# Quantised activations written in float16 as multiples of its smallest number, and x transposed by DMA

**Trace summary.** One profiled execution on the slowest core, in us unless ns is written; L12 is line 12 of the kernel. 1 busy time (PEld: TensorE's weight loads), 2 busy tenths in 40 slices (PEclk: granted clock), 3 DMA queues, 4 the chain that ended last, 5 costly groups with the idle time before them and its releaser, 6 DMA issues.

```text
span 240.8 us, 3020 instructions
## 1 busy us (share of the span) xinstructions
PE 204.7 (85%) x900; PEld 96.0 (40%) x918; DVE 192.2 (80%) x381; ACT 144.3 (60%) x178; POOL 156.3 (65%) x214
## 2 busy tenths in 40 slices
PE   8710219298699979999999999999999999999994
PEld 6200007144234434444444444454444444444441
DVE  0599977978998988999899888769996798877221
ACT  2588969595899952465667313476880176565300
POOL 2995947487772999899279988740398895243300
PEclk9985556979979999999999999999999999999999
DMA  6999998370000061342204563303027305400892
GB/s 240 419 428 422 397 428 346 110 285 1 1 0 0 10 117 51 59 116 65 68 7 81 115 164 102 59 16 73 0 45 175 90 0 131 88 0 3 183 209 87
DMA packets 40832, 31.26 MB, mean 130 GB/s; under 512 B 34416, under 2 KB 34544, under 8 KB 39280
## 3 DMA queue, kind: packets, MB, share of 16 engines
q1 hardware_dynamic: 40672, 30.94, 42.4%
q10 hardware_dynamic: 144, 0.13, 0.3%
HBM read 18.48 MB, written 4.19 MB: 94 GB/s over the span
## 4 chain that ended last, share of the span: by engine, by line
PE 70%; DVE 11%; POOL 8%; issue 4%; DMA 3%; ACT 2%; SPq 0%; DVEq 0%; POOLq 0%
PE pD L972 23%; PE pU L956 21%; PE pG L943 20%; PE pA L921 4%; DMA hid<-in_masks 2%; DVE x L1288 2%; DVE probs L1253 2%; POOL stage_a L495 2%; DMA stage_b<-stage_b 1%; DVE up_w L1403 1%; DVE down_w L1403 1%; PE pA L931 1%; POOL mask_bias L428 1%; POOL attn_bias L420 1%; ACT gate_w L687 1%
## 5 line engine op out<-in xcount | busy, mean ns | idle before, releaser
L729 ACT ACTIVATE hid<-pG,act_g 128x512 f32<-128x512 f32 x64 | 43.6, 685 | 48.6 <-PE pG L943 46.9
L943 PE MATMUL pG<-gate_w,xqT 128*128 128x512 bf16 x250 | 64.7, 387 | 4.7 <-DVE xqT L1333 4.4
L956 PE MATMUL pU<-up_w,xqT 128*128 128x512 bf16 x251 | 63.2, 384 | 0.3
L972 PE MATMUL pD<-down_w,stage_b 128*128 128x512 bf16 x249 | 57.7, 379 | 1.7 <-DMA stage_b<-stage_b 1.4
L1341 DVE TENSOR_TENSOR hid<-pU,hid 128x512 f32<-128x512 f32 x64 | 43.5, 684 | 8.1 <-PE pU L956 7.4
L735 ACT ACTIVATE hid<-hid,round_c,inv 128x1024 f32<-128x1024 f32 x32 | 39.0, 1234 | 15.3 <-DVE inv L1359 15.3
L514 POOL TENSOR_SCALAR stage_b<-hid 128x1024 bf16<-128x1024 f32 x32 | 33.5, 1046 | 12.1 <-ACT hid L735 10.9
L943 PEld LDWEIGHTS pG<-gate_w,xqT 128*128 128x128 bf16 x256 | 25.2, 99 | 39.7 <-issue 9.3
L956 PEld LDWEIGHTS pU<-up_w,xqT 128*128 128x128 bf16 x256 | 25.3, 99 | 31.8 <-issue 1.9
L972 PEld LDWEIGHTS pD<-down_w,stage_b 128*128 128x128 bf16 x256 | 24.9, 98 | 31.8 <-issue 3.0
L502 POOL TENSOR_SCALAR out_scale<-den,act_u,down_k 128x1 f32<-128x1 f32 x16 | 5.9, 369 | 27.0 <-DVE den L1356 27.0
(11 more groups left out here) (96 smaller groups left out, 284.6 us busy)
## 6 DMA issues: line engine op xcount, KB each, us to landing
stage_a<-in_L_ffn_w_gate SPq DMA_DIRECT2D x4, 1024.0 KB, 10.6
stage_b<-in_L_ffn_w_up SPq DMA_DIRECT2D x4, 1024.0 KB, 19.0
stage_a<-in_L_ffn_w_down SPq DMA_DIRECT2D x4, 1024.0 KB, 8.0
stage_b<-in_x SPq DMA_DIRECT2D x2, 1024.0 KB, 6.5
out<-x SPq DMA_DIRECT2D x8, 256.0 KB, 2.4
out<-stage_b SPq DMA_DIRECT2D x8, 256.0 KB, 2.1
ctx_s<-in_ctx SPq DMA_DIRECT2D x4, 256.0 KB, 7.9
x<-in_x SPq DMA_DIRECT2D x2, 512.0 KB, 7.6
```

The costliest lines, as they stand in the source:

```text
L729: act.activation(hid[:, t % NH, n * 512:(n + 1) * 512], pG[c % NG][:, :], ACT.Silu, scale=act_g[:, t:t + 1]).then_inc(silu_done, 1)
L943: ins = pe.matmul(pG[c % NG][:, :], xqT[:, t // TILES % 2, t % TILES, k, :], gate_w[:, n, k, :], start=k == 0, stop=k == KD - 1)
L956: ins = pe.matmul(pU[c % NU][:, :], xqT[:, t // TILES % 2, t % TILES, k, :], up_w[:, n, k, :], start=k == 0, stop=k == KD - 1)
L972: ins = pe.matmul(pD[t % ND][:, :], hidT[:, t % 2, k, :], down_w[:, k // KD, k % KD, :], start=k == 0, stop=k == KI - 1)
```

**Old kernel.**

| what | value |
|---|---|
| time, median of 3 (lowest to highest) | 242.94 us (242.57 to 243.21) |
| profiled execution, its own time | 242.59 us |
| its span | 240.8 us |
| TensorE matmul busy | 204.7 us, 85% |
| VectorE busy | 192.2 us, 80% |
| POOL busy | 156.3 us, 65% |
| ScalarE busy | 144.3 us, 60% |
| TensorE in the chain that ended last | 70% of the span |
| moved by DMA | 31.26 MB |

**Reference program.**

```python
def _quant_weight(w):
    scale = jnp.mean(jnp.abs(w)) + EPS
    wq = jnp.clip(jnp.round(w / scale), -1.0, 1.0)
    return (wq, scale)

def _quant_act(x):
    s = jnp.max(jnp.abs(x), axis=-1, keepdims=True) / 127.0 + EPS
    xq = jnp.clip(jnp.round(x / s), -128.0, 127.0)
    return (xq, s)

def _qlinear(x, w):
    wq, ws = _quant_weight(w)
    xq, xs = _quant_act(x)
    y = jnp.einsum('bsi,oi->bso', xq, wq)
    return y * xs * ws
...
gate = jax.nn.silu(_qlinear(x, w_gate))
up = _qlinear(x, w_up)
return _qlinear(gate * up, w_down)
...
x = x + tanh(g_xattn) * xattn(ctx, ctx, mask_SxS2, mask_BxS2, layernorm(x), Wq, bq, Wk, bk)
x = x + tanh(g_ffn) * ffn(layernorm(x), w_gate, w_up, w_down)
```

**Modification.** ScalarE (tiles 0 and 1) or POOL scales centred x and writes it straight into a new float16 tile xq16, as a multiple of 2^-24; the scales carry the factor 2^24, and no constant is added. The hidden values are treated the same way by ScalarE, and `hidden_16` is gone with its semaphores. xqT, the hidden tiles and the ternary weights are float16. TensorE transposes x for pairs 0 and 1 only; for pairs 2 to 7 SyncE's queue transposes each tile by DMA, so `copy_xT` stays for pairs 0 and 1. POOL has two small steps fewer in `std2` and one fewer in `up_scales`; VectorE has a new reciprocal of two columns, and computes den1 in one instruction for a pair. The hand-written order of all engines is rearranged (the beginning of VectorE's is shown last).

```diff
-LOW = 1536.0
 ROUND = 1.5 * 2.0 ** 23
-MAGIC = ROUND + float(0x6600)
+
+UNIT = 2.0 ** 24
+
+E2 = (EPS_Q * UNIT) ** 2
...
+        TRANSPOSE_BY = "PPDDDDDD"
+
+        def quantised_x(engine, t):
+            who = QUANTISE_BY[t]
+            engine.wait_ge({"A": xq_act, "V": xq_dve, "P": xq_pool}[who], upto(QUANTISE_BY, t))
+
+        def transposed_x(engine, t):
+
+            j = t % TILES
+            loads = sum(TRANSPOSE_BY[i // 2] == "D" for i in range(j, t + 1, TILES))
+            engine.wait_ge(xqT_loaded[j], 16 * loads)
+
+        def xq16_free(engine, t):
+            if t >= TILES:
+                t -= TILES
+                if TRANSPOSE_BY[t // 2] == "D":
+                    transposed_x(engine, t)
+                else:
+                    engine.wait_ge(xT_done, upto(TRANSPOSE_BY, t // 2))
...
+            def transpose_x(t):
+                b, j = divmod(t, TILES)
+                quantised_x(sp, t)
+                if b >= 2:
+
+                    sp.wait_ge(up_done, NC * (t - 2 * TILES + 1))
+                sp.dma_start_transpose(xqT[:, b % 2, j, :, :], xq16[:, j, :]).then_inc(xqT_loaded[j], 16)
...
             def transpose_hidden(t, h):
-                wait_short(sp, t, h)
+                wait_quantised(sp, t, h)
...
-                pool.tensor_scalar(ve2[:, t0:t1], mv2[:, t0:t1, 1], EPS_LN, 1.0, ALU.add, ALU.mult)\
+                pool.tensor_scalar(ve2[:, t0:t1], mv2[:, t0:t1, 1], E2, EPS_LN * E2, ALU.mult, ALU.add)\
                     .then_inc(ve2_done, 1)
                 pool.wait_ge(ve2_done, p + 1)
-                pool.tensor_tensor(sd2[:, t0:t1], ve2[:, t0:t1], halves[:, 0:1].broadcast_to([P, 2]),
-                                   ALU.pow).then_inc(sd2_done, 1)
-                pool.wait_ge(sd2_done, p + 1)
-                pool.tensor_scalar(nsd2[:, t0:t1], sd2[:, t0:t1], -EPS_Q, 1.0, ALU.mult, ALU.mult)\
-                    .then_inc(std2_ready, 1)
-                pool.tensor_tensor(rs2[:, t0:t1], ve2[:, t0:t1], halves[:, 1:2].broadcast_to([P, 2]),
-                                   ALU.pow).then_inc(std2_ready, 1)
+                pool.tensor_tensor(esd2[:, t0:t1], ve2[:, t0:t1], halves[:, 0:1].broadcast_to([P, 2]),
+                                   ALU.pow).then_inc(esd2_ready, 1)
...
-                pool.wait_ge(ninv1_ready, t // 2 + 1)
-                pool.tensor_scalar(probs[:, t % TILES, :], probs[:, t % TILES, :], ninv1[:, t:t + 1], MAGIC,
-                                   ALU.mult, ALU.add).then_inc(xq_pool, 1)
+                pool.wait_ge(inv1_ready, t // 2 + 1)
+                xq16_free(pool, t)
+                pool.tensor_scalar(xq16[:, t % TILES, :], probs[:, t % TILES, :], inv1[:, t:t + 1], 1.0,
+                   ALU.mult, ALU.mult)\
+                    .then_inc(xq_pool, 1)
...
             def gate_scales(p):
                 t0, t1 = pair(p)
-                pool.wait_ge(den1_done, t1)
-                pool.wait_ge(std2_ready, 2 * p + 2)
-                pool.tensor_tensor(xs[:, t0:t1], den1[:, t0:t1], rs2[:, t0:t1], ALU.mult).then_inc(xs_done, 1)
+                pool.wait_ge(den1_done, p + 1)
+                pool.wait_ge(resd2_ready, p + 1)
+                pool.tensor_tensor(xs[:, t0:t1], den1[:, t0:t1], resd2[:, t0:t1], ALU.mult).then_inc(xs_done, 1)
                 if p == 0:
                     pool.wait_ge(nws_done, 1)
                 pool.wait_ge(xs_done, p + 1)
-                pool.tensor_scalar(act_g[:, t0:t1], xs[:, t0:t1], nws[:, 0:1], 1.0, ALU.mult, ALU.mult)\
+                pool.tensor_scalar(act_g[:, t0:t1], xs[:, t0:t1], nws[:, :], 1.0, ALU.mult, ALU.mult)\
                     .then_inc(act_g_ready, 1)
 
             def up_scales(p):
                 t0, t1 = pair(p)
                 if p == 0:
-                    pool.wait_ge(nws_done, 2)
-                pool.tensor_scalar(act_u[:, t0:t1], xs[:, t0:t1], nws[:, 1:2], 1.0, ALU.mult, ALU.mult)\
-                    .then_inc(act_u_done, 1)
-                pool.wait_ge(act_u_done, p + 1)
-                pool.tensor_scalar(act_e[:, t0:t1], act_u[:, t0:t1], 1.0 / EPS_Q, 1.0, ALU.mult, ALU.mult)\
+                    pool.wait_ge(wscale_done, 2)
+                pool.tensor_scalar(act_e[:, t0:t1], xs[:, t0:t1], wscale[:, 1:2], 1.0, ALU.mult, ALU.mult)\
                     .then_inc(act_e_ready, 1)
...
             def quantise_hidden(t, h):
                 pool.wait_ge(inv2_ready, t + 1)
-                part = hid[:, t % NH, h * 1024:(h + 1) * 1024]
-                pool.tensor_scalar(part, part, inv2[:, t:t + 1], ROUND, ALU.mult, ALU.add).then_inc(hq_pool, 1)
-
-            def hidden_16(t, h):
                 short_free(pool, t, h)
-                wait_quantised(pool, t, h)
                 out16, part = short_args(t, h)
-                pool.tensor_scalar(out16, part, -ROUND, 1.0, ALU.add, ALU.mult).then_inc(h16_pool, 1)
...
             def quantise_x(t):
-                act.wait_ge(ninv1_ready, t // 2 + 1)
-                act.activation(probs[:, t % TILES, :], probs[:, t % TILES, :], ACT.Identity,
-                               scale=ninv1[:, t:t + 1], bias=magic_c[:, :]).then_inc(xq_act, 1)
+                act.wait_ge(inv1_ready, t // 2 + 1)
+                xq16_free(act, t)
+                act.activation(xq16[:, t % TILES, :], probs[:, t % TILES, :], ACT.Identity,
+                               scale=inv1[:, t:t + 1]).then_inc(xq_act, 1)
...
             def quantise_hidden(t, h):
                 act.wait_ge(inv2_ready, t + 1)
-                part = hid[:, t % NH, h * 1024:(h + 1) * 1024]
-                act.activation(part, part, ACT.Identity, scale=inv2[:, t:t + 1], bias=round_c[:, :])\
-                    .then_inc(hq_act, 1)
-
-            def hidden_16(t, h):
                 short_free(act, t, h)
-                wait_quantised(act, t, h)
                 out16, part = short_args(t, h)
-                act.activation(out16, part, ACT.Identity, bias=nround_c[:, :]).then_inc(h16_act, 1)
+                act.activation(out16, part, ACT.Identity, scale=inv2[:, t:t + 1]).then_inc(hq_act, 1)
...
             def transpose_x(p):
                 for t in range(*pair(p)):
-                    pe.wait_ge({"A": xq_act, "V": xq_dve, "P": xq_pool}[QUANTISE_BY[t]], upto(QUANTISE_BY, t))
+                    quantised_x(pe, t)
                 for i in range(2):
-                    halves16 = probs[:, (2 * p + i) % TILES, :].bitcast(F16)\
-                        .rearrange("p (c two) -> p c two", two=2)
                     for k in range(KD):
-                        ins = pe.transpose(pA16[:, KD * i + k, :], halves16[:, k * P:(k + 1) * P, 0], ident[:, :])
+                        ins = pe.transpose(pA16[:, KD * i + k, :], xq16[:, (2 * p + i) % TILES, k * P:(k + 1) * P],
+                                           ident[:, :])
                 ins.then_inc(xT_done, 1)
 
             def gate(t, n):
                 c = NC * t + n
-                if n == 0 and t % 2 == 0:
-                    pe.wait_ge(xqT_ready, t // 2 + 1)
+                if n == 0 and TRANSPOSE_BY[t // 2] == "D":
+                    transposed_x(pe, t)
+                elif n == 0 and t % 2 == 0:
+                    pe.wait_ge(xqT_ready, upto(TRANSPOSE_BY, t // 2))
...
+            def inverse_std2(p):
+                t0, t1 = pair(p)
+                dve.wait_ge(esd2_ready, p + 1)
+                dve.reciprocal(resd2[:, t0:t1], esd2[:, t0:t1]).then_inc(resd2_ready, 1)
+
             def inverse_x(p):
                 t0, t1 = pair(p)
                 dve.wait_ge(am1_done, t1)
-                dve.wait_ge(std2_ready, 2 * p + 1)
-
-                for t in range(t0, t1):
-                    dve.tensor_scalar(den1[:, t:t + 1], am1[:, t:t + 1], -1.0 / QMAX, nsd2[:, t:t + 1],
-                                      ALU.mult, ALU.add).then_inc(den1_done, 1)
-                dve.wait_ge(den1_done, t1)
-                dve.reciprocal(ninv1[:, t0:t1], den1[:, t0:t1]).then_inc(ninv1_ready, 1)
+                dve.wait_ge(esd2_ready, p + 1)
+
+                dve.scalar_tensor_tensor(den1[:, t0:t1], am1[:, t0:t1], UNIT / QMAX, esd2[:, t0:t1], ALU.mult, ALU.add)\
+                   .then_inc(den1_done, 1)
+                dve.wait_ge(den1_done, p + 1)
+                dve.reciprocal(inv1[:, t0:t1], den1[:, t0:t1]).then_inc(inv1_ready, 1)
 
             def reciprocal_scale(p):
                 t0, t1 = pair(p)
@@ -1327,11 +1310,11 @@
 
             def copy_xT(p):
                 b = p // 2
-                dve.wait_ge(xT_done, p + 1)
+                dve.wait_ge(xT_done, upto(TRANSPOSE_BY, p))
                 if b >= 2:
                     dve.wait_ge(up_done, NC * (TILES * (b - 2) + 2 * (p % 2) + 2))
-                dve.tensor_scalar(xqT[:, b % 2, 2 * (p % 2):2 * (p % 2) + 2, :, :].rearrange("p j k t -> p (j k) t"),
-                                  pA16, -LOW, None, ALU.add).then_inc(xqT_ready, 1)
```

(304 more changed lines are left out.)

547 lines of the change are left out of this document (237 added, 310 removed).

**Estimate beforehand.** The prediction took TensorE as the bound late in the kernel, and VectorE and waits for weights earlier. Sum: 242.9 - 3.7 (transposes) - 1.3 (early start) - 1.5 (idle time) = 236.4 us, between 232 and 241.

**After the run.** Change in run time: -4.9%.

The changed kernel takes 230.92 us (230.44 to 230.99, 4 runs), against 242.88 us of the kernel before beside it (242.57 to 243.21, 4 runs). The ratio is 0.9513, with an interval of 0.9493 to 0.9532: 12.0 us less. The profiled execution spans 229.1 us.

A forecast was written before the change was run, and what follows sets the result against it.

The forecast's parts named there:

- The early start: In the first 90 us: shorter first-pair std2 and an earlier first copy of transposed x; 1.3 us kept.
- The transposes: On TensorE, 48 of 64 transposes (pairs 2 to 7) leave the path, at 76 ns each: 3.7 us.
- Idle time won back between 60 and 90 us: Of TensorE's 3.5 us idle between 60 and 90 us, 1.5 us come back.
- The relief of POOL: POOL loses hidden_16, 33.5 us; where TensorE is the bound this buys nothing by itself, paying only in the first 90 us.
- float16 runs as bfloat16 did: TensorE's matmuls keep their size and were expected to run in float16 as in bfloat16; no time counted.
- The rival, stalls of the shared queue: x transposes, hidden ones and stores share one in-order queue; two stalls (6.7 us): about 246 us; slower by over 0.3%: 0.10.

The follow-up runs named there:

- the old amount of work in the new order: Changed kernel with long scale steps, hidden values scaled in float32 by ScalarE, then 32 separate POOL 16-bit steps put back; DMA transposes kept: 251.12 us, ratio 1.0353.

**Why the prediction was wrong.**

The prediction said 236.4 us with a range down to 232; the kernel took 230.92. The direction was right, the gain was nearly double.

The main cause of the measured 12.0 us is the early start of the gate matmuls, 39.45 us instead of 46.43 us: it is 7.0 of the 11.7 us by which the last matmul ends earlier. Of the 7.0 us, 1.75 us came with the new arithmetic alone in the old order, and the rest with the new order of the first 40 us. TensorE's transposes of the first pair end at 36.2 us instead of 42.0, and the copy that the gate matmuls wait for ends 3.2 us after them instead of 4.2.

That the start sets the end was tested both ways. With two ternary chunks of weights put back ahead of the first copy of transposed x, the first gate matmul moved to 45.30 us and the kernel took 236.40 us, 5.5 more; with the context of batch 1 loaded late again, 48.99 us and 240.20 us, 9.3 more. The two costs are not to be added: each undoes the same start. In the changed kernel, in these two, and in one with only the long scale steps put back, the time from the first gate matmul to the last matmul is 186.4, 185.8, 186.6 and 187.5 us, whether it starts at 39 or at 49 us: a later start is carried to the end. The other 4.7 us are a shorter stretch from the first gate matmul to the last matmul, 186.4 us instead of 191.1; TensorE's transposes are the largest term of it, with 2.7 us.

- **The early start, predicted 1.3 us: the step that failed.** The prediction saw that VectorE reaches the first copy of transposed x sooner, but kept only 1.3 us, since the first up group now waits behind more ternary work. The start came 7.0 us earlier and all of it was kept. The up group did not become the next wall: it began at 46.87 us instead of 50.24, only 3.4 us earlier, but TensorE had four gate groups of tile 0 and a score to run first. The new waits there, for ScalarE's silu, are 0.8 and 0.5 us.
- **The transposes, predicted 3.7 us: right that they leave the path, wrong on what they cost.** The prediction took the time that they are busy, 76 ns each. From the start of a set of eight to the start of the group behind it are 0.45 us, 56 ns each, so the 48 take 2.7 us of TensorE's time. Yet with TensorE's transposes alone put back the kernel took 236.19 us, 5.3 more: 2.3 us are further idle time of TensorE, of which one wait of 1.7 us comes from where that experiment put a transpose. The predicted 3.7 us is too much for TensorE's own time and too little for the whole.
- **Idle time won back between 60 and 90 us, predicted 1.5 us.** It was 3.5 us and is 1.1 us, so 2.4 us came back there. The prediction also left out the clock: after the wait of 2.1 us at 64 us the kernel before ran at granted clock 0.50 from about 68 to 71 us, by estimate a loss of 1.7 us, and the changed kernel at 1.00. Over the whole stretch only 0.6 us of idle time came back (4.1 to 3.5), since smaller waits arose at 45, 48 and between 157 and 177 us.
- **The relief of POOL buys nothing by itself on the bound engine, and pays only in the first 90 us: held in the old order, and missed what the new one needs.** With the new arithmetic alone, in the old order, the kernel took 239.74 us, 2.8 less: 1.75 us is an earlier start and 0.9 us a shorter stretch, in which a wait of 1.4 us at 85 us for the first hidden transpose is gone. But with the separate 16-bit step and the long scale steps put back into the new order it took 251.12 us, 20.2 more, while the scale steps alone cost 0.6 us, within the intervals. So the new order gains only with the one-step write, at least where that experiment put the 32 separate steps, and a sum that treats arithmetic and order as separate terms can't show it.
- **float16 runs as bfloat16 did:** held, 385 ns a matmul against 387, also with values that are all multiples of 2^-24.
- **The rival, stalls of the shared queue:** did not happen. A transpose of x lands 2.5 us after its issue, TensorE never waited for one, and its waits for hidden transposes fell from 1.4 to 0.7 us. The prediction called the DMA engines busy 21 to 36% in the stretches it read; between 60 and 70 us its own row has 0.00.

Taken one after the other, the parts come to 2.8 us for the arithmetic, 3.6 us for the order (239.74 to 236.19 us), and 5.3 us for the DMA transposes; the 0.3 us that is left of the 12.0 is the difference between the two times of the kernel before (242.88 and 242.57 us). These shares hold for this sequence only: no kernel had the DMA transposes in the old order. The 3.6 us is small for a start that moves by 5.0 us, because the kernel with the new order and TensorE's transposes idles 3.1 us more on the way than the one with the old order. Which of these waits a better placing of those transposes would save stays open.

**What to carry to other kernels.**

Where one engine is busy almost without a gap from its first real instruction to its last, the end moves nearly one for one with that first instruction: here 5.85 us at the start became 5.2 us at the end, and 9.5 became 9.8. Then ask what stands ahead of it on every in-order engine and load queue that is not needed for it, and price the move by the start, not by the busy time that is saved. Price what leaves such an engine from start to start and not by its busy time, since neighbouring groups overlap. And a shorter path that seems to buy nothing in the given order can be what allows a better one: test a change of arithmetic and a change of order apart and together.

**What the runs showed of the hardware.**

Some instructions of VectorE and POOL hold each other up until one has ended. In the kernel with the two ternary chunks first, two VectorE instructions of one kind, on 128x2048 elements each, took 3.00 us beside a POOL instruction and 1.28 us alone (timeline: start us, us, engine, line, operation):

```profile
38.49 2.42 POOL L519 TENSOR_SCALAR stage_b<-stage_b,winv 128x2048 f32<-128x2048 f32 x1
...
38.99 3.00 DVE L1389 TENSOR_SCALAR gate_w<-stage_a,winv 128x2048 int16<-128x2048 f32 x1
...
42.63 1.28 DVE L1389 TENSOR_SCALAR up_w<-stage_b,winv 128x2048 int16<-128x2048 f32 x1
```

It ends 1.1 us after POOL's does. The other way round, in the changed kernel POOL's step on two columns took 1.64 us, until VectorE's ternary instruction was done, and 0.27 us when nothing was in its way:

```profile
28.71 1.64 POOL L507 TENSOR_SCALAR act_g<-xs,nws 128x2 f32<-128x2 f32 x1 [0.18 <-POOL xs L503]
...
29.02 1.28 DVE L1389 TENSOR_SCALAR gate_w<-stage_a,winv 128x2048 int16<-128x2048 f32 x1
...
48.46 0.27 POOL L507 TENSOR_SCALAR act_g<-xs,nws 128x2 f32<-128x2 f32 x1
```

The Trainium skill, page "SBUF — State Buffer", section "Who interferes with whom", says that a VectorE instruction that uses both its ports and a GpSimd instruction exclude each other for the whole instruction. The first set of rows agrees roughly: POOL's instruction still ran for 1.92 us when VectorE's began, and 1.92 and 1.28 us are 3.20, against 3.00 measured. The second agrees in its end, at 30.3 us for both. Not every pair does this: in the changed kernel VectorE's copy into xqT ran from 38.71 us beside a POOL instruction of 2.41 us and took its usual 0.68 us.

Between the kernel before and the changed one, the mean of this instruction on the up weights fell from 2.20 to 1.27 us. In the kernel before the slow one stands in the chain that ended last, ahead of the first copy of transposed x, and so does a residual step that takes 0.73 us elsewhere (start us, us, what):

```profile
38.82 2.28 DVE x L1288
...
41.10 2.93 DVE up_w L1403
```

So part of the late start of the kernel before was VectorE held up beside POOL; no run separates this part.

TensorE's granted clock has two levels here, 1.00 (2.4 GHz) and 0.50 (1.2 GHz), and the lower one came back in mid-kernel after quite short waits. In the kernel before, TensorE idled 2.1 us at 64 us, and the clock was 0.50 from about 68 to 71 us:

```profile
66.35 1.12 PE L910 MATMUL pA<-ctx_s,params_s 128*128 128x512 f32 x2 [2.13 <-DVE probs L1253]
```

With the old amount of work in the new order it idled 2.4 us at 69 us and 3.9 us at 191 us, and the clock was 0.50 between 73 and 75 us and between 196 and 198 us. After shorter waits it stayed at 1.00: 1.4 us at 85 us in the kernel before, 0.8 us at 66 us in the changed kernel, and 1.9 us at 137 us with the old amount of work in the new order.
